# Moving the addition of the next group's positions from GpSimd to VectorE in a fused token pipeline

## The chip, the cores and the metric

One core of one Trainium2 chip runs the whole program. Its engines are TensorE (PE in the profile, with PEld for its weight loads), VectorE (DVE), ScalarE (ACT), GpSimd (POOL) and SyncE (SP, which only issues transfers here). Each runs its own list of instructions in order, and they wait for each other on semaphores. The metric is the device time of one execution in microseconds (us); smaller is better.

## The reference, cut to what matters

Four sequences of 1024 tokens, 256 features each, all in float32:

```python
h = emb_table[x] + pe                       # token embedding plus position
h = h + attn(layernorm(h))                  # retention, 16 heads, gated, then a gated feed-forward part
h = h + moe(layernorm(h))                   # 32 experts, two per token, at most 308 tokens per expert
```

The layer norm takes its mean and variance from `emb + pe`, so the positions must have been added before the statistics are taken, and the sum itself is used again as the residual.

## The kernel before, in words

The 4096 tokens are cut into G = 8 groups of 512 (four tiles of 128 tokens, the tile index is j). A first phase of about 430 us runs nine steps, s = 0 to 8. Step s does three things at once: the retention of group s ("first" in the code), the feed-forward part and the routing of group s - 1 ("second"), and the head of group s + 1 ("ahead": positions, layer norm, transposed features, queries). A second phase runs the 32 experts and is not touched by the change.

The order on each engine is the order of the code in `step` of that engine's block. What matters here:

- GpSimd, step s: adds the residual into `hf` (L494), issues the four gathers of embedding rows of group s + 1 into `hres` (L421), from step 2 on issues eight scatters of routed rows into `xe` (L482), and then runs `head`: it waits for the gathers, issues the load of the next indices `idxg` (L432), and adds the positions `pe_tab` to `hres` in one instruction of 128x1024 elements (L436). `head_roots` then turns the statistics into reciprocal roots (L442 to L452), and four powers follow for the heads' norms (L505).
- VectorE, step s: masks the scores of the retention in four chunks c = 0 to 3, four instructions each (`mask`, L1050, `sm<-bank,const`), and between them does the feed-forward part's products (`glu`, L1033, `su`), their low halves (`split`, L1042, `prodl`), the states (L1063 and L1066) and the heads' variances (L1075). Between `glu(2)` and `mask(2)` stands `head_stats(s + 1)`: it waits on `h_set`, which the addition sets, and takes mean and variance of `hres` with four BN_STATS (L841) and four BN_AGGR (L845). `head_norm` (L863) uses them later in the step.
- TensorE, step s: chunk c multiplies the masked scores by the values (`bank<-sm,vz`) and waits on `sc_masked` for all four masks of the chunk. Between the chunks it does the feed-forward part's products (`bank<-x2h,Winh` and its kind).
- SyncE loads the positions two groups ahead, once `h_set` says that the table is free.

Group 0 has its positions added on VectorE at the start, in four instructions (L870). Step 7 has no next group, so the addition on GpSimd runs seven times, in steps 0 to 6. In step 0 VectorE also makes the low halves of the weights (L882 `Wvl`, L919) before the first masks.

Of the kernel before, what the change touches and what calls it, by code (L numbers as in the profile page):

```python
# [10 lines left out]
ALU = mybir.AluOpType  # L11
# [8 lines left out]
J = 4  # L20
# [63 lines left out]
def build(nc, idx, emb, consts, positions, empty, vecs, rows, wq, wk, wv, wg, wo, w_in, w_out, gate_w, gate_b, w1, b1, w2, b2,  # L84
          out, xe):
    ctx = ExitStack()
    with ctx:
        place = [ctx]

        def sb(name, shape, dt=f32):  # L90
            return place[-1].enter_context(nc.sbuf_tensor(name, shape, dt))

        def sem(name):
            return ctx.enter_context(nc.semaphore(name))
# [39 lines left out]
        hres = [sb(f"hres{n}", [P, J, D]) for n in range(2)]  # L134
        a = [sb(f"a{n}", [P, J, D]) for n in range(2)]
        an = sb("an", [P, J, D])
        pe_tab = sb("pe_tab", [P, J, D])
# [50 lines left out]
        def tiny(n):  # L188
# [41 lines left out]
        first_idx_in, idx_in, emb_landed = sem("first_idx_in"), sem("idx_in"), sem("emb_landed")  # L230

        h_set, stats_h, ve_h_set, va_h_set, r1_set, r2_set, a_set, an_set, abo_set = (
            sem(n) for n in ("h_set", "stats_h", "ve_h_set", "va_h_set", "r1_set", "r2_set", "a_set", "an_set", "abo_set"))
# [22 lines left out]
        w_high, w_low, xnl_set, pe_in = sem("w_high"), sem("w_low"), sem("xnl_set"), sem("pe_in")  # L256
# [34 lines left out]
        def wait(eng, s, n):  # L291

            if isinstance(n, int) and n <= 0:
                return
            eng.wait_ge(s, n)

        def wait_apart(eng, s, n):

            wait(eng, s, n)
            if not isinstance(n, int):  # L300
                eng.sem_inc(passed, 1)
# [111 lines left out]
        def _(pool):  # L413
# [11 lines left out]
            def head(g, par):  # L425
                if g == 0:
                    for j in range(J):
                        pool.wait_ge(emb_first[j], 16)
                else:
                    wait_apart(pool, emb_landed, 16 * J * g)  # L430
                if not isinstance(g, int) or g < G - 1:
                    pool.dma_start(idxg[:, :], idx[g + 1]).then_inc(idx_in, 16)  # L432
                if g == 0:
                    return
                wait_apart(pool, pe_in, 16 * (g + 1))
                pool.tensor_tensor(hres[par][:, :, :], hres[par][:, :, :], pe_tab[:, :, :],  # L436
                                   ALU.add).then_inc(h_set, 1)

            def head_roots(g, par):

# [23 lines left out]
            pool.wait_ge(consts_set, 4)  # L464
            pool.wait_ge(in_small, 16 * 5)
            head(0, 0)
            head_roots(0, 0)
            gather(1, 1)
# [17 lines left out]
            def step(s, par, first, second, ahead, seq):  # L486
# [12 lines left out]
                if ahead:  # L499
                    head(s + 1, 1 - par)  # L500
                    head_roots(s + 1, 1 - par)
# [326 lines left out]
        def _(dve):  # L828
# [10 lines left out]
            def stats(x, st, mv, done, n_bn):  # L839
                for j in range(J):  # L840
                    last = dve.bn_stats(st[:, j, :], x[:, j, :])  # L841
                last.then_inc(bn, 1)
                wait_apart(dve, bn, n_bn)
                for j in range(J):
                    last = dve.bn_aggr(mv[:, j, :], st[:, j, :])  # L845
                last.then_inc(done, 1)
# [5 lines left out]
                return n + ahead + which  # L852

            def head_stats(g, par, n_bn):
                wait(dve, h_set, g)
                stats(hres[par], st_h, mv_h, stats_h, n_bn)

# [160 lines left out]
            def step(s, par, first, second, ahead, seq):  # L1018
# [110 lines left out]
                if ahead:  # L1129
                    head_stats(s + 1, 1 - par, bn_count(s, ahead, 0))  # L1130
# [688 lines left out]
```

## Time and profile before

| what | value |
|---|---|
| runs of the kernel before | 1050.63 us median, 1050.45 to 1051.52 |
| the profiled execution's own time | 1052.91 us, its span 1051.1 us |
| TensorE busy | 983.0 us (94%) |
| VectorE busy | 821.1 us (78%) |
| GpSimd busy | 578.8 us (55%) |
| ScalarE busy | 564.6 us (54%) |

The span runs from the first to the last instruction. Shares are averages over both phases; a wait in one step is read from the rows of that step. A row's time in brackets is how long its engine stood idle before it, and who released it.

### The profile page before, as it was taken

What the parts mean: (1) busy time and instruction counts of PE and PEld (TensorE: products, weight loads), DVE (VectorE), ACT (ScalarE), POOL (GpSimd) and SP (SyncE); (2) the same over time, 40 slices, a digit from 0 to 9 for tenths busy, and PEclk for the clock granted to TensorE, in tenths of its full rate; (3) what the DMA queues carried; (4) which work ended last, traced back from release to release, by engine and by line L of the source; (5) the groups of instructions that cost most, each with busy time, mean ns of one, the idle gap of its engine ahead of it and who ended that gap; (6) DMA issues with size and microseconds to landing.
All of it is one profiled execution on the core that took longest, in us unless ns stands there. A gap on an engine that the chain in (4) does not pass through costs nothing.

```text
span 1051.1 us, 24238 instructions
## 1 busy us (share of the span) xinstructions
PE 983.0 (94%) x8847; PEld 878.2 (84%) x8847; DVE 821.1 (78%) x1832; ACT 564.6 (54%) x1024; POOL 578.8 (55%) x438
## 2 busy tenths in 40 slices
PE   2889999999999999998989999999999999999983
PEld 1657887878788888886739999999999999999983
DVE  4867878788787978777557888888888888988861
ACT  3435554545545455543335666666666666676641
POOL 5253567565757667544241655665556555655563
PEclk9999999999999999999989999999999999999997
DMA  8764020211111010003033567655665567655722
GB/s 262 190 161 98 13 71 23 60 42 41 61 41 51 25 55 8 31 7 104 30 120 123 164 169 207 189 170 168 202 205 166 171 186 208 171 177 173 208 61 30
DMA packets 52061, 122.04 MB, mean 116 GB/s; under 512 B 9797, under 2 KB 36223, under 8 KB 43796
## 3 DMA queue, kind: packets, MB, share of 16 engines
q1 hardware_dynamic: 32307, 101.22, 30.2%
q0 software_dynamic: 19680, 19.82, 9.9%
q8 instruction: 50, 0.82, 0.3%
q14 instruction: 24, 0.19, 0.1%
HBM read 90.60 MB, written 33.36 MB: 118 GB/s over the span
## 4 chain that ended last, share of the span: by engine, by line
PE 73%; DVE 11%; POOL 6%; issue 4%; ACT 2%; DMA 1%; POOLq 0%; SPq 0%; ACTq 0%; DVEq 0%
PE bank L1339 66%; DVE sm L1050 3%; POOL xe L482 2%; PE bank L1708 2%; PE bank L1699 2%; ACT an L592 1%; PE bank L1353 1%; DVE prodl L1042 1%; PE bank L1347 1%; POOL hres L436 1%; POOL hf L494 1%; DVE small L841 1%; POOL small L505 1%; PE bank L1677 1%; POOL xe L537 1%
## 5 line engine op out<-in xcount | busy, mean ns | idle before, releaser
L808 ACT ACTIVATE he<-bank,B 128x308 f32<-128x308 f32 x256 | 132.7, 518 | 178.8 <-PE bank L1339 174.3
L545 POOL TENSOR_TENSOR W2l<-W,W2h 128x1024 fp32r<-128x1024 f32 x31 | 97.6, 3149 | 182.8 <-ACT W2h L785 182.8
L1316 DVE CAST heh<-he 128x308 fp32r<-128x308 f32 x256 | 136.8, 534 | 66.0 <-ACT he L808 65.7
L559 POOL DMA_INDIRECT out<-yw,meta x96 | 158.3, 1649 | 36.1 <-issue 29.8
L1339 PE MATMUL bank<-xeh,W1h 128*128 128x308 f32 x512 | 163.7, 320 | 1.6 <-issue 1.6
L1339 PE MATMUL bank<-heh,W2h 128*128 128x308 f32 x512 | 157.2, 307 | 3.0 <-DVE yT L1299 3.0
L1339 PE MATMUL bank<-xel,W1h 128*128 128x308 f32 x512 | 156.6, 306 | 0.0
L1339 PE MATMUL bank<-hel,W2h 128*128 128x308 f32 x512 | 156.1, 305 | 0.0
L1339 PE MATMUL bank<-xeh,W1l 128*128 128x308 f32 x512 | 155.9, 304 | 0.0
L1339 PE MATMUL bank<-heh,W2l 128*128 128x308 f32 x512 | 155.7, 304 | 0.0
L1318 DVE TENSOR_TENSOR hel<-he,heh 128x308 fp32r<-128x308 f32 x256 | 122.7, 479 | 8.8
L505 POOL TENSOR_TENSOR small<-small,half 128x16 f32<-128x16 f32 x32 | 94.0, 2939 | 42.8 <-DVE small L1077 42.8
L1339 PEld LDWEIGHTS bank<-xeh,W1h 128*128 128x128 f32 x512 | 97.3, 190 | 4.0 <-issue 3.0
L1339 PEld LDWEIGHTS bank<-heh,W2h 128*128 128x128 f32 x512 | 96.5, 189 | 4.3 <-DVE yT L1299 3.5
L1339 PEld LDWEIGHTS bank<-xel,W1h 128*128 128x128 f32 x512 | 97.6, 191 | 0.2 <-issue 0.2
L1339 PEld LDWEIGHTS bank<-xeh,W1l 128*128 128x128 f32 x512 | 97.2, 190 | 0.0
L1339 PEld LDWEIGHTS bank<-heh,W2l 128*128 128x128 f32 x512 | 96.8, 189 | 0.0
L1339 PEld LDWEIGHTS bank<-hel,W2h 128*128 128x128 f32 x512 | 96.5, 188 | 0.0
L1050 DVE TENSOR_TENSOR sm<-bank,const 128x512 f32<-128x512 f32 x128 | 79.5, 683 | 19.9 <-PE bank L1339 19.4
L1286 DVE TENSOR_TENSOR W1l<-W,W1h 128x1024 fp32r<-128x1024 f32 x64 | 77.9, 1219 | 3.8 <-ACT W1h L779 3.8
L779 ACT ACTIVATE W1h<-W 128x1024 fp32r<-128x1024 f32 x64 | 67.0, 1050 | 8.6 <-DMA W<-w 8.6
L1339 PE MATMUL bank<-x2h,Winh 128*128 128x512 f32 x160 | 66.7, 417 | 1.1 <-issue 1.1
(245 smaller groups left out, 2375.6 us busy)
## 6 DMA issues: line engine op xcount, KB each, us to landing
W<-w SPq DMA_DIRECT2D x64, 1024.0 KB, 5.7
xe<-pl SPq DMA_DIRECT2D x1, 10062.0 KB
xr<-xe SPq DMA_DIRECT2D x32, 314.4 KB
pe_tab<-positions SPq DMA_DIRECT2D x8, 512.0 KB, 4.6
out<-hf SPq DMA_DIRECT2D x8, 512.0 KB, 3.2
out<-yw,meta POOLq DMA_INDIRECT x96, 6.7
Win<-w_in SPq DMA_DIRECT2D x1, 1364.0 KB
xe<-pl,slot POOLq DMA_INDIRECT x64
```

Source lines behind the costliest of these rows:

```text
L482: pool.indirect_dma_start(xe, bass.IndirectOffsetOnAxis(ap=slot[:, 2 * j + k:2 * j + k + 1], axis=0), pl[:, j, k, :], None, bounds_check=E ...
L505: pool.tensor_tensor(grst[:, H * c:H * (c + 1)], gvar[:, H * c:H * (c + 1)], half[:, 0:H], ALU.pow).then_inc(grst_set, 1)
L545: pool.tensor_tensor(W2l[b][:, t, :], W2[:, t, :], W2h[b][:, t, :].bitcast(f32), ALU.subtract).then_inc(w2l_also, 1)
L559: pool.indirect_dma_start(out, bass.IndirectOffsetOnAxis(ap=meta[b][0:SR[j], j, 0:1].bitcast(i32), axis=0), yw[b][0:SR[j], j, :], None, co ...
L779: act.activation(W1h[b][:, k, :], W1[:, k, :], ACT.Copy).then_inc(w1h_set, 1)
L808: act.activation(he[:, m % 2, :], bank[m % 4][:, 0:C], ACT.Gelu, bias=B1_col(e, m)).then_inc(h1_taken, 1)
L1050: dve.tensor_tensor(sm[:, q, :, :], bank[q][:, :].rearrange("p (h n) -> p h n", h=4), causal.unsqueeze(1).to_broadcast([P, 4, P]), ALU.mul ...
L1286: dve.tensor_tensor(W1l[b][:, k, :], W1[:, k, :], W1h[b][:, k, :].bitcast(f32), ALU.subtract).then_inc(w1l_set, 1)
L1316: dve.tensor_copy(heh[b][:, m, :], he[:, m % 2, :]).then_inc(heh_set, 1)
L1318: dve.tensor_tensor(hel[b][:, m, :], he[:, m % 2, :], heh[b][:, m, :].bitcast(f32), ALU.subtract).then_inc(hel_set, 1)
L1339: return pe.matmul(o, l, r, start=start, stop=stop, skip_group_check=loose)
L1699: ins = pe.transpose(bank[4 + k][:, j * SP_:(j + 1) * SP_], xr[b][:, j, k * P:(k + 1) * P], const[0:SP_, K_ID:K_ID + SP_])
```

## The change

The addition leaves GpSimd's `head` and becomes the first instruction of VectorE's `head_stats`, of the same shape, on the same tiles, ahead of the same statistics. VectorE now waits itself for the gathers (`emb_landed`) and for the table of positions (`pe_in`). GpSimd still waits for the gathers before it overwrites the indices.

```diff
                 if not isinstance(g, int) or g < G - 1:
                     pool.dma_start(idxg[:, :], idx[g + 1]).then_inc(idx_in, 16)
-                if g == 0:
-                    return
-                wait_apart(pool, pe_in, 16 * (g + 1))
-                pool.tensor_tensor(hres[par][:, :, :], hres[par][:, :, :], pe_tab[:, :, :],
-                                   ALU.add).then_inc(h_set, 1)
...
             def head_stats(g, par, n_bn):
+                wait(dve, emb_landed, 16 * J * g)
+                wait(dve, pe_in, 16 * (g + 1))
+                dve.tensor_tensor(hres[par][:, :, :], hres[par][:, :, :], pe_tab[:, :, :], ALU.add).then_inc(h_set, 1)
                 wait(dve, h_set, g)
                 stats(hres[par], st_h, mv_h, stats_h, n_bn)
```

VectorE's list in step 2, from the low half of the second product to the third mask; before:

```order
L1042 TENSOR_TENSOR prodl<-su,prodh 128x512 [waits prodh_set]
L1033 SCALAR_TENSOR_TENSOR su<-bank,vec,su 128x512 [waits u_taken,g_full]
L841 BN_STATS small<-hres 128x6 [waits h_set]
L841 BN_STATS small<-hres 128x6 x3
L845 BN_AGGR small<-small 128x2 [waits bn]
L845 BN_AGGR small<-small 128x2 x3
L1063 TENSOR_TENSOR stmp<-bank,state 128x64 [waits tok_taken,kv_full]
L1066 TENSOR_TENSOR state<-stmp,const 128x64 [waits kv_added]
L1050 TENSOR_TENSOR sm<-bank,const 128x512 [waits sc_full] x4
```

The same place of VectorE's list in the changed kernel, whose lines are numbered two to five lower:

```order
L1040 TENSOR_TENSOR prodl<-su,prodh 128x512 [waits prodh_set]
L1031 SCALAR_TENSOR_TENSOR su<-bank,vec,su 128x512 [waits u_taken,g_full]
L852 TENSOR_TENSOR hres<-hres,pe_tab 128x1024 [waits pe_in,emb_landed]
L836 BN_STATS small<-hres 128x6 [waits h_set]
L836 BN_STATS small<-hres 128x6 x3
L840 BN_AGGR small<-small 128x2 [waits bn]
L840 BN_AGGR small<-small 128x2 x3
L1061 TENSOR_TENSOR stmp<-bank,state 128x64 [waits tok_taken,kv_full]
L1064 TENSOR_TENSOR state<-stmp,const 128x64 [waits kv_added]
L1048 TENSOR_TENSOR sm<-bank,const 128x512 [waits sc_full] x4
```

One row is new, ahead of the statistics; everything behind it on VectorE, the third mask first of all, now stands behind the addition too.

GpSimd's list in the same step, from the residual to the powers; before:

```order
L494 TENSOR_TENSOR hf<-hres,a 128x1024 [waits xt_set,wt_set,out_done,wo_taken]
L421 DMA hres<-emb,idxg 128x256 [waits idx_in,hx_set]
L421 DMA hres<-emb,idxg 128x256 x3
L482 DMA xe<-pl,slot 9984x258 [waits slot_set,wt_set,rows_copied,slots_empty]
L482 DMA xe<-pl,slot 9984x258 x7
L432 DMA idxg<-idx 128x4 [waits emb_landed]
L436 TENSOR_TENSOR hres<-hres,pe_tab 128x1024 [waits pe_in]
L442 TENSOR_SCALAR small<-small 128x4 [waits stats_h]
```

GpSimd's list there in the changed kernel:

```order
L489 TENSOR_TENSOR hf<-hres,a 128x1024 [waits xt_set,wt_set,out_done,wo_taken]
L421 DMA hres<-emb,idxg 128x256 [waits idx_in,hx_set]
L421 DMA hres<-emb,idxg 128x256 x3
L477 DMA xe<-pl,slot 9984x258 [waits slot_set,wt_set,rows_copied,slots_empty]
L477 DMA xe<-pl,slot 9984x258 x7
L432 DMA idxg<-idx 128x4 [waits emb_landed]
L437 TENSOR_SCALAR small<-small 128x4 [waits stats_h]
```

The addition is gone behind the twelve issues and the index load; the roots follow the index load at once, with the same wait for the statistics.

## Rows read from the trace of the kernel before

**Rows 1.** Page, the chain that ended last, shares by engine
```profile
PE 73%; DVE 11%; POOL 6%; issue 4%; ACT 2%; DMA 1%; POOLq 0%; SPq 0%; ACTq 0%; DVEq 0%
```

**Rows 2.** Busy time by stretch, steps 2 and 6: stretch, length, engines, clock, DMA
```profile
129.77:187.97 58.20, 57.03 (x658) 47.62 (x658) 46.77 (x132) 30.35 (x59) 38.21 (x30) 1.00 0.15 47
...
364.85:422.44 57.59, 57.03 (x659) 47.63 (x658) 46.77 (x132) 30.37 (x59) 37.57 (x29) 1.00 0.13 39
```

**Rows 3.** Chain of waits in step 2: start, length, what
```profile
161.59 2.42 POOL hres L436
...
166.13 2.49 DVE sm L1050 x4
```

**Rows 4.** VectorE in order of time, step 2: start, length, in brackets idle before
```profile
164.03 1.41 DVE L841 BATCH_NORM_STATS2 small<-hres 128x6 f32<-128x256 f32 x4 [2.46 <-POOL hres L436]
165.47 0.38 DVE L845 BATCH_NORM_AGGREGATE small<-small 128x2 f32<-128x6 f32 x4
```

**Rows 5.** VectorE in order of time, step 3
```profile
219.12 3.63 DVE L1042 TENSOR_TENSOR prodl<-su,prodh 128x512 fp32r<-128x512 f32 x1
...
223.33 1.39 DVE L841 BATCH_NORM_STATS2 small<-hres 128x6 f32<-128x256 f32 x4
```

**Rows 6.** GpSimd in order of time, steps 1, 2 and 3
```profile
97.37 0.59 POOL L432 DMA_DIRECT2D idxg<-idx  x1 [8.97 <-DMA hres<-emb,idxg]
...
160.97 0.62 POOL L432 DMA_DIRECT2D idxg<-idx  x1
...
219.78 2.41 POOL L436 TENSOR_TENSOR hres<-hres,pe_tab 128x1024 f32<-128x1024 f32 x1
```

**Rows 7.** TensorE in order of time, third chunk of steps 2, 3 and 6
```profile
167.51 0.33 PE L1339 MATMUL bank<-vz,xnT 128*32 128x32 f32 x16
168.66 1.08 PE L1339 MATMUL bank<-sm,vz 128*32 128x128 f32 x32 [0.82 <-DVE sm L1050]
...
226.56 0.33 PE L1339 MATMUL bank<-vz,xnT 128*32 128x32 f32 x16
227.96 1.08 PE L1339 MATMUL bank<-sm,vz 128*32 128x128 f32 x32 [1.06 <-DVE sm L1050]
...
402.59 0.33 PE L1339 MATMUL bank<-vz,xnT 128*32 128x32 f32 x16
403.13 1.08 PE L1339 MATMUL bank<-sm,vz 128*32 128x128 f32 x32 [0.21 <-DVE sm L1050]
```

**Rows 8.** TensorE in order of time, third chunk of step 1
```profile
109.94 0.33 PE L1339 MATMUL bank<-vz,xnT 128*32 128x32 f32 x16
110.09 1.06 PE L1339 MATMUL bank<-sm,vz 128*32 128x128 f32 x32
```

**Rows 9.** VectorE's groups by line and shape: busy us, mean ns, idle before
```profile
L1286 DVE TENSOR_TENSOR W1l<-W,W1h 128x1024 fp32r<-128x1024 f32 x64 | 77.9, 1219 | 3.8 <-ACT W1h L779 3.8
...
L1111 DVE TENSOR_TENSOR x2l<-x2T,x2h 128x512 fp32r<-128x512 f32 x16 | 11.0, 691 | 8.5 <-ACT x2h L686 7.8
```

**Rows 10.** VectorE in order of time, step 0
```profile
28.84 1.96 DVE L882 TENSOR_TENSOR Wvl<-Wv,Wvh 128x512 fp32r<-128x512 f32 x1
...
47.19 1.40 DVE L841 BATCH_NORM_STATS2 small<-hres 128x6 f32<-128x256 f32 x4
...
49.53 2.49 DVE L1050 TENSOR_TENSOR sm<-bank,const 128x512 f32<-128x512 f32 x4 [0.16 <-PE bank L1339]
```

**Rows 11.** TensorE in order of time, step 0
```profile
35.95 0.28 PE L1339 MATMUL bank<-Wvl,xnh 128*128 128x256 f32 x1
36.07 0.28 PE L1339 MATMUL bank<-Wvh,xnl 128*128 128x256 f32 x1
36.88 1.10 PE L1588 MATMUL bank<-const,kT 128*128 128x128 f32 x8 [0.54 <-DVE kT L894]
```

**Rows 12.** VectorE in order of time, step 1
```profile
104.03 1.39 DVE L841 BATCH_NORM_STATS2 small<-hres 128x6 f32<-128x256 f32 x4
...
106.26 2.48 DVE L1050 TENSOR_TENSOR sm<-bank,const 128x512 f32<-128x512 f32 x4
```

## The prediction, made before the changed kernel ran

> **What bounds the kernel now.** I read the chain of waits first. TensorE holds 73% of it, VectorE 11% and GpSimd 6% [rows 1], so a change that touches neither TensorE's work nor its clock can gain only where TensorE stands and waits. The table by steps says how much that is: in step 2 TensorE is busy for 57.03 of 58.20 us, at the full granted clock (1.00) [rows 2]. About one us of a step is to be had, no more, and the changed instruction is read against that.
>
> Then the chain inside step 2. It runs from GpSimd's addition at 161.59 through VectorE's statistics into the third mask at 166.13 [rows 3], and from the mask into TensorE. VectorE's own rows show the same place from its side: it waits 2.46 us for the addition and starts the statistics at 164.03, so it was free at 161.57 [rows 4]. TensorE's rows show what it costs there. The product `sm,vz` starts 0.15 us behind `vz,xnT` where nothing holds it (step 1, 109.94 to 110.09) [rows 8]. In step 2 it starts 1.15 behind (167.51 to 168.66), released by the mask [rows 7]: a stall of 1.00 us.
>
> Step 3 looks different and is the same. VectorE shows no wait there, but its low half `prodl` takes 3.63 us [rows 5], where an instruction of that kind and shape takes 0.69 [rows 9]. GpSimd's addition runs from 219.78 to 222.19 [rows 6], inside that row: VectorE is held until it ends. TensorE pays 227.96 - 226.56 - 0.15 = 1.25 us [rows 7]. Steps 4 and 5 repeat steps 2 and 3. Step 6 has no index load ahead of the addition, so all is earlier, and its stall is 403.13 - 402.59 - 0.15 = 0.39 us [rows 7]. The step lengths check this: 58.20 less 1.00 and 57.59 less 0.39 [rows 2] both leave 57.20.
>
> **The change part by part.** *What VectorE gets.* Seven additions of 128x1024 with two float32 operands. The same operation at that size takes 1.219 us in 64 executions [rows 9]. It writes another float32 type there; the element count is what I go by. A wait on its own semaphore costs 0.03 (the statistics end at 165.44, the next starts at 165.47 [rows 4]). So 1.25 us per step. Bounds: not under 1.22, since no row of two operands at that size is shorter, and not over GpSimd's 2.41 [rows 6], an engine that was slower at the same job. I take 1.25, from the row of VectorE itself.
>
> *What VectorE no longer waits for.* In steps 2 and 4 it starts the addition at 161.57 and the statistics at 162.82 instead of 164.03: a lead of 1.21. In steps 3 and 5 it gets back 3.63 - 0.69 = 2.94 and pays 1.25: a lead of about 1.69. In step 6 the index load (0.62 [rows 6]) was not in the old wait, so the lead is 0.59. Each lead is larger than TensorE's stall in the same step (1.00, 1.25, 0.39), by 0.20 at least, so the stalls go entirely and the rest of the lead is spent in VectorE's next wait for scores. Sum: 2 x 1.00 + 2 x 1.25 + 0.39 = 4.89 us.
>
> *Are the operands there?* VectorE now waits for the gathers itself, and mask, state and products are queued behind it, which TensorE waits for. In step 2 GpSimd passed its own wait for the gathers at 160.97 with no idle time before it [rows 6], ahead of 161.57. In step 1, where the transfers were slowest, GpSimd waited until 97.37 [rows 6]; VectorE comes there at about 104 [rows 12]. These waits are free. SyncE's load of the next table hangs on `h_set`, which comes with the statistics of steps 0 and 1 now instead of ahead of them; that table is not used before the same place of the next step.
>
> *Step 0, a loss and a gain.* There the addition on GpSimd lay well ahead, and no row shows the statistics waiting for it [rows 10]. Now 1.25 us go between statistics at 47.19 and the third mask at 49.53, which has 0.16 us of slack [rows 10], and TensorE follows the masks one by one there: loss 1.09. But the low half `Wvl` at 28.84 took 1.96 us instead of 0.69 [rows 10], the mark of the same hold. VectorE's row of weights then moves up 1.27, until TensorE's own products bound it: these come 0.12 apart, so the transposes that started at 36.88 could start at 36.19 [rows 11]. Gain 0.69 of the 1.27. Net: 0.40 lost. Bounds of this: from a gain of 0.18 (all of 1.27) to a loss of 1.09 (none).
>
> *Step 1.* GpSimd's addition was done early there too. The third mask moves from 106.26 to 107.51 and ends at 109.99 [rows 12]; TensorE wants it at 110.09 [rows 8]. Nothing is lost, with a tenth to spare.
>
> *GpSimd* loses 2.41 us seven times; its roots then start when the statistics are done, some 1.2 us sooner, and no row shows anyone late for them. Worth nothing.
>
> Total: 4.89 - 0.40 = 4.49 us. The profiled execution took 1052.91 with a span of 1051.1, so I expect about 1048.4 and 1046.6 of one like it; the median of the runs, 1050.63, lies 2.3 below it, and the forecast goes by the median: 1050.63 - 4.49 = **1046.1 us**.
>
> The Trainium skill, Perfetto Trace Analysis, section Optimizing Scalar/DVE Operations, speaks against the change: GpSimd and VectorE share a read port of SBUF, so moving work between the two "might not help". By that the sum would be zero and the time 1050.6. This trace agrees with the premise (3.63 us for 0.69), but it shows VectorE paying almost the whole of GpSimd's slower instruction already, in place of 1.25 of its own.
>
> **The rivals.** *The whole lead arrives.* If the third mask sets the pace of the rest of the step, too, the gain is 2 x 1.21 + 2 x 1.69 + 0.59 = 6.39, less 0.40: 1044.6. For it: VectorE's later instructions of the step follow each other closely. Against: TensorE runs with a wait of only about 1.2 us in 58 and can't save what it never waited [rows 2].
>
> *It is given back.* TensorE arrives a us early at a later wait of the step that is set by something else, say GpSimd's roots and powers. All of it lost, with step 0's loss: 1051.0; half lost: 1048.6. For it: TensorE does wait in other places (57.03 of 58.20). Against: step 6, which had 0.6 less stall, was 0.61 shorter, so a stall less has reached the end of the step before.
>
> *The addition is held and runs at GpSimd's pace* (slower). If VectorE's two operands are held by GpSimd as `prodl` was, and it takes 2.41, each lead shrinks by 1.19: gains of 0.02 twice, 0.50 twice, a loss of 0.60 in step 6, 1.59 in step 0, 1.09 in step 1. Together 2.2 lost: 1052.9. It turns from gain to loss near 2.1 us for the addition: the leads of 6.39 less 0.40 and over seven places that each lose what it is longer leave about 0.86 for each, on top of 1.25. For it: the row of 3.63. Against: GpSimd has then only an index load to issue and waits for the statistics; nothing of it reads a large tile then. The Trainium skill's caution, quoted above from Perfetto Trace Analysis, would come to this case here.
>
> **How the numbers follow.** Chances: the forecast 0.70, the whole lead 0.10, given back in part or whole 0.13, held 0.07. The forecast's own bounds: step 0 at its ends (1045.6 to 1046.8) and an addition up to 0.4 longer, which takes some 0.2 from steps 2 to 5 and 0.4 from steps 0 and 1 each, give 1045.3 to 1048.2. The range takes in the whole lead and the half given back: 1044.4 to 1048.7. About 0.2% (2.1 us) is what a measurement of this kernel can tell from no change. Faster by that: 0.70 + 0.10 and half of those given back, 0.87. The same: the rest of these and a held addition that costs less than its bound, 0.09. Slower: 0.04.
>
> **What would show it.** In the new profile: `hres<-hres,pe_tab` on VectorE at about 1.22 us, seven times; no wait of the statistics; `prodl` at 0.69 in steps 3 and 5; `sm,vz` 0.15 behind `vz,xnT` in the third chunk of steps 2 to 6; steps 2 to 6 shorter by 1.0, 1.25, 1.0, 1.25 and 0.4; step 1 beginning about 0.4 later. It would be wrong if the addition took over 1.6 us, if it waited for the gathers, or if TensorE's lost stalls came back at a later line of the same step.

## The result, and the profile after the change

The changed kernel took 1044.24 us in the median of 6 runs (1043.21 to 1046.86), the kernel before 1050.95 in 6 runs beside them (1050.45 to 1052.08). The ratio is 0.9935, with an interval from 0.9925 to 0.9945: faster by 0.65%, or 6.7 us. The prediction said 1046.1 with a range from 1044.4, so the sign held and the time fell just out of the lower end. The profiled execution took 1043.21 us, its span was 1041.1.

The engine rows of the page after, busy time with its share of the span and the instructions:

```profile
PE 977.7 (94%) x8847; PEld 874.8 (84%) x8847; DVE 820.3 (79%) x1839; ACT 565.2 (54%) x1024; POOL 560.9 (54%) x431
```

GpSimd lost 17.9 us of work against the table above and VectorE did not grow: the seven additions that came to it (8.5 us) are about as long as the time that its held instructions lost (8.9 us: 5.8 on `prodl` in steps 3 and 5, 1.8 on one `state` in step 1, 1.3 on `Wvl` in step 0). The chain of waits after, shares by engine, answers to [rows 1]:

```profile
PE 84%; DVE 6%; issue 2%; POOL 2%; ACT 2%; DMA 1%; SPq 0%; POOLq 0%; ACTq 0%; DVEq 0%
```

TensorE went from 73% of the chain to 84%, VectorE from 11% to 6%, GpSimd from 6% to 2%. Inside the steps the chain now runs through TensorE where it had gone through GpSimd's addition and the third mask [rows 3].

VectorE in order of time after the change, step 2 and then step 3, from the addition (in step 3 from the low half) to the third mask. They answer to [rows 4] and [rows 5]; the lines are numbered two to five lower than before:

```profile
159.66 1.22 DVE L852 TENSOR_TENSOR hres<-hres,pe_tab 128x1024 f32<-128x1024 f32 x1
160.91 1.41 DVE L836 BATCH_NORM_STATS2 small<-hres 128x6 f32<-128x256 f32 x4
...
163.02 2.48 DVE L1048 TENSOR_TENSOR sm<-bank,const 128x512 f32<-128x512 f32 x4
...
216.31 0.68 DVE L1040 TENSOR_TENSOR prodl<-su,prodh 128x512 fp32r<-128x512 f32 x1
...
217.58 1.21 DVE L852 TENSOR_TENSOR hres<-hres,pe_tab 128x1024 f32<-128x1024 f32 x1
218.82 1.41 DVE L836 BATCH_NORM_STATS2 small<-hres 128x6 f32<-128x256 f32 x4
```

The addition takes 1.22 us and the statistics follow 1.25 behind its start, without a wait in brackets. The low half `prodl` of step 3 is back at 0.68 from 3.63. The groups of VectorE by line and shape say it for all seven additions and all forty low halves (busy us, mean ns, idle before):

```profile
L1040 DVE TENSOR_TENSOR prodl<-su,prodh 128x512 fp32r<-128x512 f32 x40 | 27.5, 687 | 6.4 <-ACT prodh L633 6.4
...
L852 DVE TENSOR_TENSOR hres<-hres,pe_tab 128x1024 f32<-128x1024 f32 x7 | 8.5, 1215 | 0.0
```

TensorE in order of time, the third chunk of steps 2, 3 and 6, which answers to [rows 7]:

```profile
165.69 0.33 PE L1337 MATMUL bank<-vz,xnT 128*32 128x32 f32 x16
165.84 1.06 PE L1337 MATMUL bank<-sm,vz 128*32 128x128 f32 x32
...
223.60 0.33 PE L1337 MATMUL bank<-vz,xnT 128*32 128x32 f32 x16
223.75 1.06 PE L1337 MATMUL bank<-sm,vz 128*32 128x128 f32 x32
...
395.77 0.33 PE L1337 MATMUL bank<-vz,xnT 128*32 128x32 f32 x16
395.92 1.06 PE L1337 MATMUL bank<-sm,vz 128*32 128x128 f32 x32
```

`sm,vz` starts 0.15 us behind `vz,xnT` in all three places; the stalls of 1.00, 1.25 and 0.39 us are gone. In step 2 the mask ends at 163.02 + 2.48 = 165.50, 0.34 ahead of the 165.84 at which TensorE wants it. The table by steps after, steps 2 and 6, with the columns of [rows 2]:

```profile
128.08:185.16 57.08, 56.74 (x659) 47.45 (x658) 47.91 (x133) 30.36 (x59) 35.80 (x29) 1.00 0.15 48
358.02:415.24 57.22, 56.88 (x659) 47.56 (x658) 47.91 (x133) 30.38 (x59) 35.25 (x28) 1.00 0.13 40
```

The length of each step, from the start of TensorE's transposes of `ret` to the next such start, worked out from both traces:

| stretch | before | after | gained | predicted |
|---|---|---|---|---|
| start to the transposes that end step 0 | 68.31 | 68.57 | -0.26 | -0.40 |
| step 1 | 60.43 | 58.48 | 1.95 | 0 |
| steps 2 and 4 | 58.19, 58.21 | 57.08, 57.17 | 1.11, 1.04 | 1.00 each |
| steps 3 and 5 | 59.34, 59.33 | 57.91, 57.78 | 1.43, 1.55 | 1.25 each |
| step 6 | 57.59 | 57.22 | 0.37 | 0.39 |

Steps 2 to 6 gained 5.50 us, where 4.89 were predicted. The surprise is step 1. Rows by stretches of 2 us show it: TensorE's busy time, its instructions, its granted clock, the DMA's share and rate. Before:

```profile
70.00:72.00 2.00, 2.00 (x7) 0.52 0.68 144
72.00:74.00 2.00, 2.00 (x7) 0.62 0.67 153
```

After:

```profile
70.00:72.00 2.00, 2.00 (x9) 1.00 0.61 128
72.00:74.00 2.00, 2.00 (x10) 1.00 0.73 161
```

In the kernel before TensorE was granted half its clock there, the lower of its two levels, 1.2 GHz, right behind some 2.4 us in which it had waited for `ret`. In the kernel after the same wait is followed by the full 2.4 GHz. One matmul of 128x512 takes 0.63 us there before and 0.40 after. Between 69.6 and 78.4 us that is 1.55 of the 1.95 us.

### The profile page after: what moved, and what is told of

Same layout as the page of the kernel before. It is cut to its first block, busy times and chain, and to the rows that moved or that the text cites. A ratio compares the mean times of both kernels' runs of the same rounds, so it can differ in the third digit from the quotient of the medians.

```text
span 1041.1 us, 24245 instructions
## 1 busy us (share of the span) xinstructions
PE 977.7 (94%) x8847; PEld 874.8 (84%) x8847; DVE 820.3 (79%) x1839; ACT 565.2 (54%) x1024; POOL 560.9 (54%) x431
## 4 chain that ended last, share of the span: by engine, by line
PE 84%; DVE 6%; issue 2%; POOL 2%; ACT 2%; DMA 1%; SPq 0%; POOLq 0%; ACTq 0%; DVEq 0%
PE bank L1337 76%; PE bank L1706 2%; PE bank L1697 2%; ACT an L587 1%; DVE sm L1048 1%; PE bank L1345 1%; PE bank L1564 1%; POOL small L500 1%; PE bank L1586 1%; POOL xe L532 1%; PE bank L1675 1%; PE bank L1351 1%; PE bank L1648 1%; DMA Gw<-gate_w 0%; DVE a L1194 0%
## 5 line engine op out<-in xcount | busy, mean ns | idle before, releaser
L500 POOL TENSOR_TENSOR small<-small,half 128x16 f32<-128x16 f32 x32 | 94.1, 2942 | 42.3 <-DVE small L1075 42.3
```

The lines of the kernel that those rows point to most:

```text
L500: pool.tensor_tensor(grst[:, H * c:H * (c + 1)], gvar[:, H * c:H * (c + 1)], half[:, 0:H], ALU.pow).then_inc(grst_set, 1)
```

## The experiments

Two questions were tried: whether the mechanism is the held operand, as the prediction had it, and where the 2.2 us beyond the forecast came from. Theory A: the schedule alone, with a clock that happened to fall well. Theory B: the program decides whether TensorE runs at half speed near 70 us.

**The kernel before again**, nothing edited.

> The kernel before, unchanged, against itself, for the clock of each execution. Theory A (the schedule gains some 6 us, the rest of the measured 6.7 us is TensorE's clock, which drops to half for a few us at places that differ from execution to execution): ratio 1.000, the mean granted clock varies between executions by some 0.006, and the slow stretch near 70 us of the first profile may be lacking here. Theory B (the slow stretch near 70 us belongs to the old schedule, and the change removes it): ratio 1.000, and the stretch near 70 us is here again.

It took 1050.48 us in 11 runs, ratio 0.9991 (0.9979 to 1.0003), and its profile has the half speed again, 0.50 from 70 to 72 us.

**Step 0's addition left on GpSimd.**

```diff
+                if g == 1:
+                    wait_apart(pool, pe_in, 16 * (g + 1))
+                    pool.tensor_tensor(hres[par][:, :, :], hres[par][:, :, :], pe_tab[:, :, :],
+                                       ALU.add).then_inc(h_set, 1)
...
+                if g != 1:
                     dve.tensor_tensor(hres[par][:, :, :], hres[par][:, :, :], pe_tab[:, :, :], ALU.add).then_inc(h_set, 1)
```

> The addition stays on GpSimd in step 0 alone and is VectorE's in steps 1 to 6. Theory A: step 0 was a loss of 0.2 to 0.4 us, so this is about 6.2 us faster than before (ratio 0.994) and at least as fast as the changed kernel. Theory B: step 0 gained 1.3 us by the clock, so this is only about 5.5 us faster than before (ratio 0.9948), 1.2 us slower than the changed kernel, with the half-speed stretch near 70 us in its profile.

1045.13 us in 6 runs, ratio 0.9950 (0.9932 to 0.9969). Steps 2 to 6 are as short as in the changed kernel (57.17, 57.88, 57.17, 57.87, 57.17 us), and the transposes at the end of step 0 start at 67.96 instead of 68.57. Yet it is not the faster of the two. Its rows by stretches:

```profile
68.00:70.00 2.00, 2.00 (x10) 0.58 0.60 128
70.00:72.00 2.00, 2.00 (x7) 0.57 0.69 150
```

Half speed is back, and in this profile it costs more than the 0.6 us that step 0 saves: step 1 is 59.61 us long instead of 58.48.

**Only step 0's addition moved.** The opposite half, made on the kernel before.

```diff
-                if g == 0:
+                if g < 2:
                     return
...
+                if g == 1:
+                    wait(dve, emb_landed, 16 * J * g)
+                    wait(dve, pe_in, 16 * (g + 1))
+                    dve.tensor_tensor(hres[par][:, :, :], hres[par][:, :, :], pe_tab[:, :, :], ALU.add).then_inc(h_set, 1)
```

> The reverse: only step 0's addition is moved to VectorE, the others stay on GpSimd. Theory A: 0.2 to 0.4 us slower than before, ratio 1.000 to 1.0005, the third mask of step 0 about 0.2 us later. Theory B: about 1.3 us faster, ratio 0.9988, with full clock near 70 us.

1050.45 us in 12 runs, ratio 0.9996 (0.9983 to 1.0009): no difference. Steps 2 to 6 are those of before. Its profile has the full clock near 70 us and step 1 at 58.51 instead of 60.43, a gain of 1.9 us that the median does not show.

**The addition ahead of the second mask**, one place earlier on VectorE.

```diff
-            def head_stats(g, par, n_bn):
+            def head_add(g, par):
...
+                if ahead:
+                    head_add(s + 1, 1 - par)
```

> All seven additions on VectorE, but ahead of the second mask, where it waits for scores (2.1 us in step 0, 1.3 to 1.6 in the others), not ahead of the statistics. If the added 1.25 us cost only where VectorE has no slack, step 0 loses nothing and keeps the 0.8 us that its weights gain, and steps 2 to 6 are as in the changed kernel: about 1.0 us faster than that, some 7 us faster than before (ratio 0.993). If the gathers have not landed by then, the second mask waits for them and this is slower than the changed kernel.

1044.29 us in 6 runs, ratio 0.9932 (0.9913 to 0.9951), level with the changed kernel, where 1.0 us less was expected. Step 0 is 1.2 us shorter than in the changed kernel, since no addition stands ahead of its third mask, and half speed follows at 68 to 72 us.

**The changed kernel again**, nothing edited.

> The changed kernel once more, with nothing edited. Both theories: its median within 0.8 us of 1044.2. Theory A (the schedule gives some 5.5 us, and the rest of the 6.7 is how TensorE's granted clock happened to fall): in this second profile the clock between 69 and 74 us may be at either level, and a half-speed stretch there is as likely as not. Theory B (the old step 0 brings about the half-speed stretch near 70 us and the change removes it, some 1.3 us): the granted clock is 1.00 between 69 and 74 us again, as in the first profile of the changed kernel. Steps 2 to 6 as in the first profile, within 0.15 us each: 57.08, 57.91, 57.17, 57.78, 57.22.

1043.24 us in 6 runs, ratio 0.9933 (0.9909 to 0.9957). The steps repeat to the hundredth (57.08, 57.91, 57.17, 57.78, 57.22), and the clock from 69 to 74 us is 1.00 again.

**GpSimd kept adding at the old place**, from a constant into a scratch tile that nobody reads.

```diff
+                if g > 0:
+                    pool.tensor_tensor(scratch[:, :], const[:, 0:1000], const[:, 0:1000], ALU.add)
```

> The changed kernel, and on GpSimd, at the place where its addition stood, an addition of 128x1000 float32 from a constant into a scratch tile that nobody reads. It tests the prediction's mechanism, that VectorE's two-operand instructions are held while GpSimd adds. If they are held: in steps 3 and 5 the low half prodl takes over 3 us again and the addition 1.2 behind it, in steps 2 and 4 the addition itself takes over 2.4 us; the third mask is later than in the kernel before, and steps 2 to 5 grow by about 2.2 to 2.5 us each over the changed kernel, step 6 by about 1.5: some 1053 to 1056 us. If only the wait of the statistics for GpSimd's result mattered (rival): prodl and the addition keep their 0.69 and 1.22 us, and the time stays within 1 us of 1044.2.

1053.80 us in 10 runs, ratio 1.0031 (1.0012 to 1.0050): the whole gain is gone and some 3 us more. Against the changed kernel steps 2 to 6 grew by 1.68, 3.63, 1.58, 2.22 and 0.92 us, less than expected in steps 2, 4 and 6; step 3 has a stretch of half speed from 229 to 233 us in it. GpSimd and VectorE in order of time, steps 2 and 3:

```profile
161.36 1.91 POOL L435 TENSOR_TENSOR scratch<-const 128x1000 f32<-128x1000 f32 x1
...
220.13 1.90 POOL L435 TENSOR_TENSOR scratch<-const 128x1000 f32<-128x1000 f32 x1
```

```profile
161.24 3.12 DVE L855 TENSOR_TENSOR hres<-hres,pe_tab 128x1024 f32<-128x1024 f32 x1
...
219.44 3.15 DVE L1043 TENSOR_TENSOR prodl<-su,prodh 128x512 fp32r<-128x512 f32 x1
...
223.17 1.21 DVE L855 TENSOR_TENSOR hres<-hres,pe_tab 128x1024 f32<-128x1024 f32 x1
```

Nobody waits for this addition's result, and still 3.12 = 1.91 + 1.21: in step 2 VectorE's addition ends GpSimd's whole time plus its own behind its start, although its row starts 0.12 ahead of GpSimd's. In step 3 `prodl` is held as in [rows 5]. That is the mechanism, shown without the wait for `h_set`. The Trainium skill, SBUF — State Buffer, section Who interferes with whom, says that a VectorE instruction with two inputs in SBUF contends with a GpSimd instruction that reads SBUF, as an exclusive lock; this trace agrees, with the sum above.

**GpSimd kept busy with little to read**: a power over 128x16 elements at the same place, its result read by nobody.

```diff
+                if g > 0:
+                    pool.tensor_tensor(scratch[:, 0:H], const[:, 0:H], half[:, 0:H], ALU.pow)
```

> The changed kernel, and on GpSimd, at the place where its addition stood, a power over 128x16 elements into a scratch tile that nobody reads: it takes GpSimd about as long as the addition did (near 2.9 us) but reads next to nothing. If the loss in the kernel before came from the held operands and the wait for the result, this costs nothing: 1043.5 to 1045, prodl at 0.69 us and the addition at 1.22. If GpSimd's time itself was the loss (its roots and powers some 2.4 us later, the rival): steps 2 to 6 fall back by about half a us to a us each, 1047 to 1050 us.

1044.00 us in 8 runs, ratio 0.9936 (0.9915 to 0.9956): it costs nothing. In step 3 the power lies around VectorE's addition, which keeps its 1.22:

```profile
216.72 2.98 POOL L435 TENSOR_TENSOR scratch<-const,half 128x16 f32<-128x16 f32 x1
```

```profile
217.22 1.22 DVE L855 TENSOR_TENSOR hres<-hres,pe_tab 128x1024 f32<-128x1024 f32 x1
```

So GpSimd's own time was not the loss, and that its roots now come sooner is worth nothing, as predicted.

**A second addition on VectorE** behind the first, into a scratch tile.

```diff
                 dve.tensor_tensor(hres[par][:, :, :], hres[par][:, :, :], pe_tab[:, :, :], ALU.add).then_inc(h_set, 1)
+                dve.tensor_tensor(scratch[:, :], const[:, 0:1000], const[:, 0:1000], ALU.add)
```

> The changed kernel with a second addition of 128x1000 float32 on VectorE right behind the first, from a constant into a scratch tile: the addition costs about 2.45 us instead of 1.25. It tests the prediction's accounting at the third mask, with its break-even at about 2.1 us. By that accounting, against the changed kernel: 1.0 us lost in steps 2 and 4 each, 0.8 in steps 3 and 5 each, 1.0 in step 6, 1.2 in step 0 and 1.1 in step 1, together 6.9: about 1051 us, no better than the kernel before. If VectorE's idle fifth of the span takes it up (the rival): 1044 to 1045.5.

1049.25 us in 10 runs, ratio 0.9979 (0.9961 to 0.9996): most of the gain is lost, but 1.8 us less than the accounting said. VectorE and then TensorE in order of time, step 2:

```profile
161.81 1.22 DVE L853 TENSOR_TENSOR hres<-hres,pe_tab 128x1024 f32<-128x1024 f32 x1
162.95 1.19 DVE L854 TENSOR_TENSOR scratch<-const 128x1000 f32<-128x1000 f32 x1
164.06 1.40 DVE L837 BATCH_NORM_STATS2 small<-hres 128x6 f32<-128x256 f32 x4
```

```profile
167.84 0.33 PE L1339 MATMUL bank<-vz,xnT 128*32 128x32 f32 x16
168.69 1.08 PE L1339 MATMUL bank<-sm,vz 128*32 128x128 f32 x32 [0.52 <-DVE sm L1050]
```

The statistics start 2.25 us behind the addition instead of 1.25, so a row of 1.19 costs 1.00: rows that follow without a wait overlap a little. Less the 0.34 that the third mask had to spare in step 2, 0.66 should be lost; the steps 1 to 6 lost 0.64, 0.76, 0.59, 0.63, 0.75 and 0.62 against the changed kernel. The stall here, 168.69 - 167.84 - 0.15 = 0.70, agrees. So with the cost and the slack that these rows show, the accounting at the third mask holds to a tenth, and the rival by which VectorE's idle time takes it up is out. The break-even that the prediction put near 2.1 us for the addition lies higher: at 2.25 the kernel is still a little faster than before, although in part by the clock, which is full near 70 us here.

**Three of them repeated, and a delay alone.** The kernel with only step 0 moved gave 1050.81 us (0.9997, 0.9986 to 1.0007), full clock near 70 us again. The one with step 0 left on GpSimd gave 1044.53 (0.9938, 0.9923 to 0.9954), half speed again (0.50 from 72 to 74 us). The early one gave 1042.94 (0.9924, 0.9911 to 0.9938), half speed again (0.50 from 68 to 70 us). In the clock all three went with theory B. In time two of them did not: step 0 alone moved is level with the kernel before and the early one is 0.9 us under the changed kernel's 1043.8, as theory A had it, while the one with step 0 on GpSimd lies at the lower end of theory B's range. What was expected of them, in this order:

> The kernel before with step 0's addition alone moved to VectorE, once more, with nothing else edited. Theory B (the program decides whether TensorE runs at half speed near 70 us): the granted clock is 1.00 from 69 to 74 us again, as in this kernel's first profile. Theory A (it falls differently from execution to execution): at half speed as likely as not. With both sets of runs together, B: 1.0 to 1.5 us under the kernel before, some 1049.3; A: within 0.6 us of it.

> The changed kernel with step 0's addition alone back on GpSimd, once more. Theory B: half speed (0.50) for some 3 us between 68 and 73 us again, as in this kernel's first profile, and a median 0.7 to 1.3 us above the changed kernel's, some 1044.5 to 1045.1. Theory A: half speed as likely as not, and a median some 0.5 us under the changed kernel's, since step 0 alone is shorter: 1043.3.

> The changed kernel with the addition ahead of the second mask instead of behind it, once more. Theory B: half speed for some 3 us between 68 and 72 us again, as in this kernel's first profile, and a median within 0.5 us of the changed kernel's 1043.8. Theory A: half speed as likely as not, and a median some 1 us under it, near 1042.8, since step 0 is 1.1 us shorter in the profile and nothing else differs.

The repeat with step 0 on GpSimd shows one thing more. VectorE, GpSimd and TensorE in step 0:

```profile
26.82 3.12 DVE L885 TENSOR_TENSOR Wgl<-Wg,Wgh 128x512 fp32r<-128x512 f32 x1
```

```profile
27.01 2.38 POOL L435 TENSOR_TENSOR hres<-hres,pe_tab 128x1024 f32<-128x1024 f32 x1
```

```profile
30.00 0.57 PE L1342 MATMUL bank<-xnh,Wkh 128*128 128x512 f32 x1 [2.39 <-DVE Wgl L885]
```

GpSimd's addition came when its gathers had landed, some 0.5 us sooner than in the first profile (27.47), and held the low half `Wgl` instead of `Wvl`. TensorE waited 2.39 us for it, ran at half speed from 30 to 34 us behind that wait, and came to the transposes 3.4 us later (71.38 instead of 67.96). So what GpSimd's addition costs in step 0 is not one number: it differs between executions of one kernel.

The delay, on the kernel before:

```diff
+                if g == 1:
+                    dve.tensor_tensor(scratch[:, :], const[:, 0:1000], const[:, 0:1000], ALU.add)
```

> The kernel before, and in step 0 alone an addition of 128x1000 float32 on VectorE ahead of the statistics, from a constant into a scratch tile; GpSimd's addition stays where it was. The third mask of step 0 is some 1.1 us later, TensorE stands 0.9 to 1.0 us for it, as in the changed kernel, and the low half Wvl is held as before. Theory B in its narrow form (the pause at the third mask of step 0 is what spares TensorE the half speed near 70 us): 1.00 from 69 to 74 us, and a median within 0.7 us of the kernel before (1.0 lost, 1.5 won back). If the pause is not what decides it: half speed as in the kernel before, and some 1.0 us above it, 1051.7. Step 1: if one instruction more on VectorE's list in step 0 is what takes away its 0.27 us of issue time ahead of the norm's subtraction in step 1, that time is gone here too; otherwise it stays.

1052.80 us in 12 runs (1048.46 to 1057.06), ratio 1.0013 (0.9996 to 1.0029), inconclusive in time; its median, 1.6 us above the kernel before beside it, is not within the 0.7 of theory B's narrow form. In its profile too GpSimd's addition held `Wgl` (3.21 us) and not `Wvl`, with half speed from 30 to 34 us behind it. It has the pause of 1.06 us at step 0's third mask and the full clock behind the wait for `ret`:

```profile
70.00:72.00 2.00, 0.00 (x0) 1.00 0.71 161
72.00:74.00 2.00, 1.41 (x10) 1.00 0.78 161
```

And the 0.27 us of issue time in step 1 is gone.

Over the 14 profiles: half speed near 70 us in both of the kernel before, both with step 0 on GpSimd, both early ones, and the one in which GpSimd kept adding; full clock in both of the changed kernel, both with only step 0 moved, and those with the power, the second addition and the delay. Five kernels were profiled twice and each repeated itself. That speaks for theory B, but two profiles each do not show that the program alone decides it. Its narrow form, that the pause at step 0's third mask spares the clock, fits 13 of the 14: where GpSimd kept adding the pause stood at 52.76 us just so, and half speed followed:

```profile
52.76 1.08 PE L1340 MATMUL bank<-sm,vz 128*32 128x128 f32 x32 [1.06 <-DVE sm L1051]
```

```profile
70.00:72.00 2.00, 2.00 (x8) 0.50 0.62 137
```

The traces hold a rival to this. TensorE's first matmuls of 128x512 take 0.63 us each; the first of about 0.40 stands at these places in the first and the second profile of the kernel before:

```profile
25.81 0.40 PE L1339 MATMUL bank<-xnl,Wqh 128*128 128x512 f32 x1
```

```profile
28.48 0.39 PE L1339 MATMUL bank<-xnl,Wkh 128*128 128x512 f32 x1
```

So the moment at which the full clock comes differs by 2.7 us between executions of one program. From that matmul to the transposes behind the wait for `ret` it is 41.3 to 42.3 us in six of the seven profiles with the full clock, and 39.6 to 41.2 or 42.5 us in six of the seven with half speed, the one in which GpSimd kept adding (40.95) among them. The two left over, the delay (44.97) and the repeat with step 0 on GpSimd (44.39), are those with half speed at 30 us already. This was read from the rows afterwards, the two kinds come as close as 0.1 us to each other, and no run sets that time by itself. But by it the level near 70 us hangs on the single execution as well as on the program, and a median need not follow two profiles. What decides it stays open.

## Why the prediction missed

*The mechanism at the third mask: right.* Held operand, wait for the result, and a stall of TensorE that goes entirely: the rows above show each, and the two scratch additions show what undoes it.

*The price of the addition: right.* 1.22 us and 1.25 from start to start, as taken.

*The sum of the stalls, 4.89: too small by 0.6.* It measured 5.50. The third chunk gave back what was said: 1.00 in step 2 and 1.25 in step 3, the whole of the stalls. Left out were a wait of the states' transposes in steps 3 and 5 (0.13 in step 3) and, in step 2, products ahead of the third chunk that came 0.14 closer together, for which no row names a cause.

*Step 0, a loss of 0.40: measured 0.26.* Both terms were there. Rows of step 0 after, which answer to [rows 10]:

```profile
28.93 0.68 DVE L880 TENSOR_TENSOR Wvl<-Wv,Wvh 128x512 fp32r<-128x512 f32 x1
```

```profile
52.33 1.08 PE L1337 MATMUL bank<-sm,vz 128*32 128x128 f32 x32 [1.06 <-DVE sm L1048]
```

`Wvl` was freed and TensorE waits 1.06 us for the third mask. The first scores had moved up 0.74, from 38.88 to 38.14, where 0.69 was said. That this agrees is in part luck: both terms were read from one execution, and where GpSimd's addition holds `Wgl` instead, the old step 0 is some 3 us longer.

*Step 1, nothing lost or gained: wrong.* Without the 1.55 of the clock it gained 0.4. VectorE's subtraction of the mean had stood 0.27 us in issue time before and does not after. That time stands in both profiles of the kernel before and in none of the twelve others, all of which have an instruction more on VectorE's list ahead of it, the delay among them; why is not shown. Behind step 6 another 0.2 came, of which most is issue time of TensorE ahead of step 8's first products (1.14 to 0.81).

*TensorE's clock: the step that failed.* The argument opened with a change that touches neither TensorE's work nor its clock, and then held the clock to be the same on both sides without a term or a bound for it. The runs list a mean granted clock each. Over all groups of runs the kernel before has 84 with a clock, median 1050.80 and mean clock 0.9884; the changed one 12 runs, 1043.84 and 0.9899. Runs with a mean clock of 0.990 alone are 1049.65 in the mean of 27 and 1044.26 in that of 4: 5.4 us apart. That is what the schedule gives; the table's rows and the 0.2 behind them sum to 5.8 without the 1.55 of step 1. A line through the 84 runs gives 0.76 us for 0.001 of clock, so the higher clock is worth some 1.1 us, an estimate, since the line also takes in executions with other waits. Together they make the gap between 4.49 and some 6.9: about one us of small terms in the schedule and one to one and a half of clock.

How much of the clock is the stretch near 70 us is not settled. The pairs of profiles tie it to the program, the rival above to the single execution. Of the medians two agree: the kernels with step 0 on GpSimd (1044.86 in 12 runs) and with the early addition (1043.59) do not beat the changed one as their shorter step 0, by 0.6 and 1.2 us, would have it; for the first of them, executions in which `Wgl` is held would do the same. One does not: moving step 0 alone left the median at 1050.70 in 24 runs. Half speed also falls differently between 500 and 570 us and at the end, places that the change does not touch: behind step 7 the two profiles of the kernel before took 573.45 and 572.34 us, those of the changed one 570.48 and 570.29. So the profiles lie further apart (10.0 and 9.1 us in their spans) than the medians, and what they give for the clock is not what a median run had.

*The rivals.* The whole lead would have given 1044.6, close to the result, and is still out: steps 2 to 6 gained 5.50 and not 6.39, and 0.34 us of the lead in step 2 lies idle ahead of TensorE. Given back: no sign of it. Held at GpSimd's pace: the kernel with GpSimd's scratch addition is that case made real, and it was slower. Here GpSimd has nothing large to read at that time. The Trainium skill, Perfetto Trace Analysis, section Optimizing Scalar/DVE Operations, warned that moving work between the two engines "might not help". By that nothing would have changed, and the measurement decides against it here: 6.7 us were gained.

## What to carry to other kernels

When one engine's two-operand instruction is several times as long as its kind elsewhere, read what GpSimd does in the same microseconds: VectorE may already be paying for GpSimd's slower instruction, and then doing it on VectorE is cheaper than it looks. Price the move by the stall of the engine that waits last, not by the lead won, and test it with a scratch instruction of the same shape. And where a wait ahead of TensorE appears or goes, give the clock behind it a term and a bound of its own: here it was worth as much as a whole stall.

## What the runs showed of the hardware

- Where GpSimd's addition falls differs between executions, and with it the VectorE instruction that is held: in step 0 `Wvl` at 1.55 to 1.96 us in four profiles, `Wgl` at 3.12 and 3.21 in two.
- Between VectorE and GpSimd the hold goes both ways. In step 2 of the kernel with the power, VectorE's addition started at 159.47 us, 0.22 ahead of the power, and kept its 1.22; the power took 3.80 us instead of the 2.98 of step 3.
- That GpSimd is busy is not enough: 1.9 us of its addition of 128x1000 held VectorE in full, 3.0 us of its power over 128x16 not at all. That the amount read makes the difference is likely, but the two differ in operation too.
- Half speed near 70 us was there in both profiles or in neither of each of five kernels, and in both of the kernel before but in neither of that with step 0's addition moved. In the kernel before the matmuls of 128x512 from 70.2 to 73.2 us took 0.63 us each instead of 0.40.
